# A routed FFN with session conditioning: the transposes of c on VectorE, in 32x32 blocks of 32-bit words, instead of on TensorE

## The chip, the core and the metric

The kernel runs on one core of a Trainium2 chip. The metric is the device time of one execution in microseconds (us); each kernel is timed in several runs, and their median is given. In the text and in the rows PE is TensorE (PEld its weight loads), DVE is VectorE, ACT is ScalarE, POOL is GpSimd and SP is SyncE, which here only issues DMAs.

## What is computed

The input x has 64 batches of 32 channels and 512 times, in f32. Each batch has an id of a session (0 to 7), an id of an adapter (0 to 31) and a length. A first layer conditions and adds, a second one is a linear layer with a low-rank adapter and a routed low-rank term. Cut to what matters:

```python
# layer 0: the condition, for each batch b
h   = einsum('bct,bch->bht', x * (channel < channel_counts[b]), W_sess[session[b]]) + b_sess[session[b]]
h   = gelu(h)                                    # 64 hidden values for each time
c   = einsum('bht,hs->bst', h, W2) + b2          # back to 32 rows
c   = c * (time < seq_len[b])
# layer 0: the FFN; its weight is unpacked from 4 bits, 512 x 512, f16
x1  = x + (c.astype(f16) @ W16 + bias16)
# layer 1: base weight, adapter, and then the routed FFN, of which
# everything linear is folded into products of weights made at the start
y   = x1 @ Wb.T + bb + (x1 @ A[adapter].T) @ B[adapter].T
out = x1 + y @ W.T + b + routed low-rank term of y (top 2 of 8 experts by a soft rule)
```

## The kernel before

**Tiles.** 64 batches of 32 rows make 2048 rows of 512 times. A tile is 128 rows, that is four batches; there are 16 tiles (`NT`). A quadrant (32 partitions) of a tile is one batch.

**Stages.** The start (to about 31 us) transposes and splits the weights W, multiplies them with the base weight (G), unpacks the 4-bit weight into `W16` on DVE, and loads x. From there to some 63 us PE makes the products L with the adapters' B, and the first six tiles run their first layer between these. From 65 us on a loop over n = 6 to 15 (`S_MAIN` to `NT`) does for every n one step of each part: seven of the fourteen matmuls of `main` of an older tile, the low-rank part of tile n-3 (`h_and_z`), the condition of tile n (`cond`), the FFN of tile n-1 interleaved with the transposes of x1 of tile n-2 (`ffn_and_x1`), the transposes of c of tile n (`c_transposes`), and `hidden` of tile n+1. After the loop (125 us) PE does the rest of `main` for the tiles that it hasn't reached, the routing is worked out on DVE, and `delta` adds the routed term.

**The order is written out by hand.** Every engine has its own list of calls, and they are held together by semaphores: an engine does its list in order, and a wait at the head holds all that stands behind it. f32 products that need precision are done as three f32r products of a high and a low part; ACT writes the high part (L419), DVE the low part (`lo_of`, L599).

**The way of c in one tile t,** which the change touches:
- POOL gathers the session's weights for tile t (L337) and masks the channels (L343).
- `hidden(t)`, L1114 to L1134: PE multiplies, for each of the four batches j and each half q of the times, 32 rows of x with a 32x64 weight. The result lies in bank j, half q of the times on partitions 64q to 64q+63. It waits for `s_c16` of tile t-1.
- ACT applies gelu (L486), four instructions.
- `cond(t)`, L1136: PE multiplies with W2, so that c lies in banks 0 and 1 (a half of the times each), batch j in quadrant j.
- DVE's `time_mask(t)` (L755) has made `mask16`, which is 1 where the time is under the length; `make_c(t)` (L766) adds b2, applies the mask and writes `c16` in f16, two buffers.
- PE's `c_transposes(t)` (L1154): four transposes of 128x128 f16, every fourth time in each, into half a bank (`ps_ct`). DVE's `cT_copy(t)` (L782) copies them to `cT16`, one buffer.
- `ffn_and_x1` (L1176): four matmuls with c^T as weights and `W16` as the moving operand; ACT evicts them to f16 (L419), DVE adds the bias (`f_bias`, L742) and x (`make_x1`, L747).

PE's and DVE's order around it in the loop:

```python
main(t, at + 5, 2); h_and_z(n - 3); cond(n)                       # PE
ffn_and_x1(n - 1, n - 2); c_transposes(n); hidden(n + 1)          # PE
sum_hz(n - 3); mask_h(n - 3); make_c(n); f_bias(n - 1)            # DVE
cT_copy(n); x_lo(n - 2); make_x1(n - 1); time_mask(n + 1)         # DVE
```

In every second step DVE begins with `add_main` (L791), five times in all; then come `hT_lo` and `add_z`. `A_lo` (L666) splits the adapters' A early on, `L_lo` (L662) the products L. The ids and lengths come by DMA into row 0 of `ids_i` and are copied to `ids_row` (L613); SP loads the packed weight q into `wide` (L246). SP also fetches the adapters' A for every tile (L276), and POOL the rows of L (L358) that `main` adds at L1231; the first of these gathers stands behind the gather of weights that waits for `hidden(6)`.

## Time and profile before

| what | us |
|---|---|
| median of the three timed runs | 180.38 |
| lowest and highest run | 179.27, 181.18 |
| span of the profiled execution | 177.5 |
| the profiled execution's own time beside its span | not recorded; the median lies 2.9 above the span |
| PE busy in the span | 170.4 |
| DVE busy | 128.9 |
| ACT busy | 71.5 |
| POOL busy | 67.1 |

The span goes from the first to the last instruction of the profiled execution; the timed runs hold what lies around it as well. PE's busy time counts matmuls whose ends are modelled, so it overlaps and says less than the chain of waits, which follows the last instruction back to what released it.

### The profile page before, as it was taken

Reading aid. Unit: us, or ns where it says so; the run is one execution under the profiler, and the core shown is the slowest. Engines: PE = TensorE matmul, PEld = TensorE weight load, DVE = VectorE, ACT = ScalarE, POOL = GpSimd, SP = SyncE. Lnnn points to the kernel's source line nnn. Section 1 sums busy time; section 2 is a strip of 40 time slices with the busy share of each in tenths; the row PEclk is TensorE's granted clock in tenths of the full one; section 3 lists DMA queues with packets and bytes.
Section 4 is the critical chain, followed back from the end, with each engine's and each line's share of the span. In section 5 each row is a group of like instructions: output and inputs, shape, how many; then the busy total and the mean of one; then the engine's idle time right before and its main releaser. Section 6 shows DMA issues by size and latency. Waiting matters only on the chain.

```text
span 177.5 us, 4033 instructions
## 1 busy us (share of the span) xinstructions
PE 170.4 (96%) x1333; PEld 121.0 (68%) x1333; DVE 128.9 (73%) x316; ACT 71.5 (40%) x165; POOL 67.1 (38%) x96
## 2 busy tenths in 40 slices
PE   6999999999999999799999999999999999999993
PEld 2767654665666766566776677667779868778881
DVE  4699999967497685696978777759464578866941
ACT  0481782372755363463466346634232401023000
POOL 6177822021343618744752851044042822420000
PEclk9999999999999999999999999999999999999998
DMA  3999940789376513974262356224203354662993
GB/s 104 286 297 220 286 152 7 251 224 335 120 282 204 188 52 92 285 243 146 77 177 76 100 163 182 60 65 163 59 23 130 98 182 150 199 213 108 361 360 119
DMA packets 25677, 30.36 MB, mean 171 GB/s; under 512 B 7465, under 2 KB 16809, under 8 KB 25657
## 3 DMA queue, kind: packets, MB, share of 16 engines
q1 hardware_dynamic: 21392, 18.81, 33.5%
q0 software_dynamic: 3648, 11.08, 19.6%
q10 hardware_dynamic: 616, 0.22, 0.5%
q8 instruction: 11, 0.18, 0.4%
q14 instruction: 10, 0.07, 0.1%
HBM read 19.34 MB, written 6.55 MB: 146 GB/s over the span
## 4 chain that ended last, share of the span: by engine, by line
PE 77%; DMA 9%; SPq 5%; issue 3%; DVE 2%; ACT 1%; POOL 1%; DVEq 0%; POOLq 0%
PE ps_all L1227 24%; PE ps_all L1176 7%; PE ps_all L1078 7%; PE ps_all L1201 5%; PE ps_all L1132 5%; PE ps_all L1231 4%; PE ps_all L1143 4%; DMA bb_raw<-in_L_cond_base_bias 4%; PE ps_all L1180 3%; PE ps_all L1199 3%; SPq L242 3%; DMA WT<-L_dram,idx_l 3%; PE ps_all L1154 2%; DMA x_all<-in_L_ffn_W 2%; PE ps_all L1374 2%
## 5 line engine op out<-in xcount | busy, mean ns | idle before, releaser
L1227 PE MATMUL ps_all<-G,xT_all 128*128 128x512 f32 x192 | 52.5, 406 | 0.0
L1227 PEld LDWEIGHTS ps_all<-G,xT_all 128*128 128x128 f32 x192 | 34.1, 189 | 10.4 <-issue 4.6
L337 POOL DMA_INDIRECT wsel<-in_L_cond_W_sess,idx_w x16 | 17.2, 1076 | 47.1 <-PE ps_all L1132 41.6
L599 DVE TENSOR_TENSOR xT_all<-ps_all,xT_all 128x512 fp32r<-128x512 f32 (+2 forms) x37 | 18.8, 509 | 11.9 <-ACT xT_all L419 11.3
L486 ACT ACTIVATE gel<-ps_all,bsess 128x256 f32<-128x256 f32 x64 | 25.1, 476 | 5.4 <-PE ps_all L1132 5.2
L349 POOL DMA_INDIRECT lz<-L_z_dram,idx_l x16 | 15.8, 987 | 24.3 <-PE ps_all L1214 22.8
L419 ACT ACTIVATE xT_all<-ps_all 128x512 fp32r<-128x512 f32 (+1 forms) x36 | 16.3, 455 | 14.7 <-PE ps_all L1214 8.8
L1176 PE MATMUL ps_all<-W,cT 128*128 128x512 f16 x64 | 21.2, 381 | 0.0
L358 POOL DMA_INDIRECT WT<-L_dram,idx_l x16 | 15.9, 994 | 13.7 <-PE ps_all L1231 10.2
L599 DVE TENSOR_TENSOR x_all<-x_all,ps_all 128x512 f32<-128x512 f32 (+1 forms) x24 | 14.8, 661 | 8.5 <-PE ps_all L1374 6.0
L419 ACT ACTIVATE f<-ps_all 128x512 f16<-128x512 f32 x16 | 9.5, 597 | 21.9 <-PE ps_all L1176 21.9
L1180 PE MATMUL ps_all<-ident,x_all 128*128 128x128 f32 x64 | 16.5, 273 | 0.1
L1176 PEld LDWEIGHTS ps_all<-W,cT 128*128 128x128 f16 x64 | 6.1, 97 | 10.0 <-issue 6.4
L606 DVE SCALAR_TENSOR_TENSOR c<-ps_all,b2col,mask 128x512 f16<-128x512 f32 x16 | 11.9, 746 | 0.4 <-PE ps_all L1143 0.3
L1048 PE MATMUL ps_all<-WT,Wbs 128*128 128x512 f32 x48 | 12.1, 401 | 0.1
L1078 PE MATMUL ps_all<-WT,xT_all 128*128 128x512 f32 x48 | 12.0, 399 | 0.0
L599 DVE TENSOR_TENSOR f<-f,bias 128x512 f16<-128x512 f16 x16 | 6.8, 424 | 7.0 <-ACT f L419 6.4
L1231 PE MATMUL ps_all<-WT,xT_all 128*128 128x512 f32 x32 | 10.5, 408 | 1.1 <-DMA WT<-L_dram,idx_l 1.1
L599 DVE TENSOR_TENSOR x_all<-x_all,f 128x512 f32<-128x512 f32 x16 | 11.0, 688 | 0.1
L1132 PE MATMUL ps_all<-x_all,wsel 32*64 32x256 f32 x256 | 11.0, 399 | 0.1
L419 ACT ACTIVATE hm<-ps_all 128x128 f32<-128x128 f32 x16 | 4.4, 278 | 15.6 <-PE ps_all L1201 12.0
L1048 PEld LDWEIGHTS ps_all<-WT,Wbs 128*128 128x128 f32 x48 | 8.7, 188 | 2.8 <-issue 1.0
(186 smaller groups left out, 274.0 us busy)
## 6 DMA issues: line engine op xcount, KB each, us to landing
out<-x_all SPq DMA_DIRECT2D x15, 256.0 KB, 2.9
x_all<-in_x SPq DMA_DIRECT2D x3, 1024.0 KB, 5.3
az<-AT SPq DMA_DIRECT2D x44, 64.0 KB, 2.0
Wbs<-AT SPq DMA_DIRECT2D x20, 64.0 KB
x_all<-in_L_ffn_W SPq DMA_DIRECT2D x2, 512.0 KB, 4.4
x_all<-in_L_cond_base_weight SPq DMA_DIRECT2D x4, 256.0 KB, 7.1
x_all<-in_L_cond_lora_B_w SPq DMA_DIRECT2D x4, 256.0 KB, 6.8
x_all<-in_x SPq DMA_DIRECT2D x2, 512.0 KB, 7.5
```

The costliest lines, as they stand in the source:

```text
L337: nc.gpsimd.indirect_dma_start(wsel[:, u, :], None, W_sess.rearrange("s c h -> (s c) h"), bass.IndirectOffsetOnAxis(idx_w[:, t:t + 1], 0)) ...
L358: nc.gpsimd.indirect_dma_start(L_rows[:, u, :, :].rearrange("p h d -> p (h d)").bitcast(F32), None, L_dram, bass.IndirectOffsetOnAxis(idx_ ...
L419: return nc.scalar.activation(dst, src, ACT.Copy)
L486: nc.scalar.activation(gel[:, j, :], ps[j][:, 0:TH], ACT.Gelu, bias=bsess[:, BT * t + j:BT * t + j + 1]).then_inc(s_gelu, 1)
L599: return nc.vector.tensor_tensor(o, a, bb_, op)
L1048: last = mm(G_bank[k][:, :], Wbs[:, a, j, k * P:(k + 1) * P], WT[:, c, j, :], start=j == 0 and q == 0, stop=j == KC - 1 and q == 2, skip_g ...
L1078: last = mm(ps_7[:, :], lBs[:, a, j, rows], WT[:, c, j, :], start=j == 0 and q == 0, stop=j == KC - 1 and q == 2)
L1132: last = mm(ps[j][HID * q:HID * (q + 1), 0:TH], wsel[rows, t % NW, :], x_all[rows, t, TH * q:TH * (q + 1)], start=True, stop=True, skip_gr ...
L1176: last = mm(ps_f[:, :], cT16[:, c * P:(c + 1) * P], W16[:, c, :], start=c == 0, stop=c == KC - 1)
L1180: last = nc.tensor.transpose(ps_x[:, c * P:(c + 1) * P], x_all[:, u, c * P:(c + 1) * P], ident[:, :])
L1227: mm(dst, xT_all[:, t, a * KC + j, :], G[:, c, j, :], start=i == 0, stop=False, skip_group_check=True)
L1231: last = mm(dst, xT_all[:, t, NX - 1, :], L_rows[:, t % NW, i - NP, :], start=False, stop=i == NP + 1, skip_group_check=True)
```

## The change

c is transposed by DVE, which can do that within blocks of 32x32 only. So the layout is changed until such blocks are enough. Times are taken in pairs (two f16 make one 32-bit word). `hidden` takes as half q the pairs q, q+2, q+4 and so on, thus reads x with gaps: two f32, and then two left out. `cond` puts into quadrant g of c a range of 64 columns of each of the four batches, so that a quadrant holds one range of 128 times of all four batches, and not one batch. The mask has to follow: `iota16` now holds the times in the new order, and `len16` the length of every batch less 128 times the quadrant, in pairs; DVE compares the two tensors (`time_mask`). `c_transpose(t)` then transposes `c16`, read as 128x256 words of 32 bits, into one of two buffers of `cT16`, and the FFN takes every second f16 of it as weights. PE's `c_transposes`, their half bank and DVE's `cT_copy` go. To make room in SBUF, `c16` uses one buffer (the second still holds the scales), `zsum` has two instead of three, `cz2` lies in `zall`, `ident16` goes, and `ids_i` lies in the place of q, so that SP waits for `s_row` ahead of q; ACT loads the adapter ids once more into `lora_i`.

The diff, cut to its core (the calls of `cT_copy` in DVE's list outside the loop become `c_transpose` in the same places, those of `c_transposes` on PE go):

```diff
...
-        cT16 = sb("cT16", [P, D], F16)
+        cT16 = sb("cT16", [P, 2, D], F16)
...
-        zsum = sb("zsum", [P, 3, P], F32)
+        zsum = sb("zsum", [P, 2, P], F32)
         mask16 = sb("mask16", [P, D], F16)
+        len16 = sb("len16", [P, NT, 2, BT, 2], F16)
+        quad = sb("quad", [P, 1], F32)
...
-        ident16 = sb("ident16", [P, P], F16)
-        ids_i = sb("ids_i", [P, 4, NB], I32)
+        lora_i = sb("lora_i", [1, NB], I32)
...
+        ids_i = q_i[0:1, 0:4 * NB].rearrange("p (i n) -> p i n", i=4)
...
+            sp.wait_ge(s_row, 1)
             sp.dma_start(q_i, qweight.unsqueeze(1).to_broadcast([D // 8, 2, D])).then_inc(dma["q"], 16)
...
-            nc.gpsimd.iota(iota16[:, :], pattern=[[1, D]], base=0, channel_multiplier=0,
+            nc.gpsimd.iota(iota16[:, :], pattern=[[2, 2], [0, BT], [4, C], [1, 2]], base=0, channel_multiplier=0,
...
+            act.dma_start(lora_i[:, :], row(lora_ids)).then_inc(dma["lora"], 16)
...
-            nc.vector.tensor_copy(ids_row, ids_i[0:1, :, :].rearrange("p i n -> p (i n)")).then_inc(s_row, 1)
+            nc.vector.tensor_copy(ids_row, q_i[0:1, 0:4 * NB]).then_inc(s_row, 1)
             dve.wait_ge(s_masks, 1)
-            nc.vector.tensor_copy(ident16[:, :], ident[:, :]).then_inc(s_const, 1)
...
+            link(ts_(quad[:, :], pid_f[:, 0:1], pid_f[:, 1:2], float(KC), ALU.subtract, ALU.mult))
+            for q in range(2):
+                ts_(len16[:, :, q], ids_f[:, 1, :].rearrange("p (t j) -> p t j", j=BT).unsqueeze(3).to_broadcast([P, NT, BT, 2]),
+                    quad[:, 0:1], None, ALU.subtract).then_inc(s_len, 1)
...
             def sum_hz(t):
                 dve.wait_ge(s_zlo, t + 1)
-                tt(zsum[:, t % 3, :].rearrange("p (j r) -> p j r", r=RK), ps_z(t)[:, :, 0, :],
+                if t >= 2:
+                    dve.wait_ge(s_zc, t - 1)
+                tt(zsum[:, t % 2, :].rearrange("p (j r) -> p j r", r=RK), ps_z(t)[:, :, 0, :],
...
                     dve.wait_ge(s_c16, t)
-                ts_(mask16[:, :], iota16[:, :], sel[:, 1, t:t + 1], None, ALU.is_lt).then_inc(s_mask, 1)
+                by_pair = [P, 2 * BT, C, 2]
+                tt(mask16[:, :].rearrange("p (a n e) -> p a n e", a=2 * BT, e=2),
+                   iota16[:, :].rearrange("p (a n e) -> p a n e", a=2 * BT, e=2),
+                   len16[:, t].rearrange("p q j e -> p (q j) e").unsqueeze(2).to_broadcast(by_pair), ALU.is_lt).then_inc(s_mask, 1)
...
-                if t == 1:
-                    dve.wait_ge(s_deq, 1)
-                if t >= 2:
-                    dve.wait_ge(s_ctp, t - 1)
-                stt(c16[:, t % 2, :].rearrange("p (q t) -> p q t", q=2), ps_c, b2col[:, :],
-                    mask16[:, :].rearrange("p (q t) -> p q t", q=2), ALU.add, ALU.mult).then_inc(s_c16, 1)
+                if t > 0:
+                    dve.wait_ge(s_cT, t)
+                stt(c16[:, 0, :].rearrange("p (q n) -> p q n", q=2), ps_c, b2col[:, :],
+                    mask16[:, :].rearrange("p (q n) -> p q n", q=2), ALU.add, ALU.mult).then_inc(s_c16, 1)
...
-            def cT_copy(t):
-                dve.wait_ge(s_ctp, t + 1)
-                if t > 0:
-                    dve.wait_ge(s_ffn, t)
-                nc.vector.tensor_copy(cT16[:, :], ps_ct).then_inc(s_cT, 1)
...
+            def c_transpose(t):
+
+                dve.wait_ge(s_c16, t + 1)
+                if t >= 2:
+                    dve.wait_ge(s_ffn, t - 1)
+                nc.vector.transpose(cT16[:, t % 2, :].bitcast(I32), c16[:, 0, :].bitcast(I32)).then_inc(s_cT, 1)
...
                     make_c(n)
+                    c_transpose(n)
                 if 7 <= n < 11:
                     constant_rows_of_Bstk(n - 7)
                 if n - 1 < NT:
                     f_bias(n - 1)
-                if n < NT:
-                    cT_copy(n)
...
-                pe.wait_ge(s_cT, 1)
...
-                        last = mm(ps[j][HID * q:HID * (q + 1), 0:TH], wsel[rows, t % NW, :], x_all[rows, t, TH * q:TH * (q + 1)],
+                        last = mm(ps[j][HID * q:HID * (q + 1), 0:TH].rearrange("h (m e) -> h m e", e=2), wsel[rows, t % NW, :],
+                                  x_all[rows, t, :].rearrange("c (m q e) -> c q m e", q=2, e=2)[:, q],
...
-                for j in range(BT):
+                for g in range(P // C):
                     for q in range(2):
                         half = slice(HID * q, HID * (q + 1))
-                        last = mm(ps[q][C * j:C * (j + 1), TH:D], W2s[half, :], gel[half, j, :], start=True, stop=True,
-                                  skip_group_check=True)
+                        last = mm(ps[q][C * g:C * (g + 1), TH:D].rearrange("s (j n) -> s j n", j=BT), W2s[half, :],
+                                  gel[half, :, HID * g:HID * (g + 1)], start=True, stop=True, skip_group_check=True)
                 last.then_inc(s_cond, 1)
-
-            def c_transposes(t):
-                pe.wait_ge(s_c16, t + 1)
-                if t == 0:
-                    pe.wait_ge(s_const, 3)
-                if t == 2:
-                    pe.wait_ge(s_cz, 1)
-                for c in range(KC):
-                    last = nc.tensor.transpose(ps_ct[:, c * P:(c + 1) * P],
-                                               c16[:, t % 2, :].rearrange("p (m k) -> p k m", k=KC)[:, c, :], ident16[:, :])
-                last.then_inc(s_ctp, 1)
...
-                        last = mm(ps_f[:, :], cT16[:, c * P:(c + 1) * P], W16[:, c, :], start=c == 0, stop=c == KC - 1)
+                        cT = cT16[:, t % 2, :].rearrange("p (q m e) -> p q e m", q=2, e=2)[:, c // 2, c % 2]
+                        last = mm(ps_f[:, :], cT, W16[:, c, :], start=c == 0, stop=c == KC - 1)
...
-                c_transposes(n)
...
-            pe.wait_ge(s_cT, NT)
+            pe.wait_ge(s_cz, 1)
...
```

## Rows read from the trace of the kernel before

**Rows 1.** The page: the span, and busy time of each engine.

```profile
span 177.5 us, 4033 instructions
...
PE 170.4 (96%) x1333; PEld 121.0 (68%) x1333; DVE 128.9 (73%) x316; ACT 71.5 (40%) x165; POOL 67.1 (38%) x96
```

**Rows 2.** The chain that ended last, shares of the span by line.

```profile
PE ps_all L1227 24%; PE ps_all L1176 7%; PE ps_all L1078 7%; PE ps_all L1201 5%; PE ps_all L1132 5%; PE ps_all L1231 4%; PE ps_all L1143 4%; DMA bb_raw<-in_L_cond_base_bias 4%; PE ps_all L1180 3%; PE ps_all L1199 3%; SPq L242 3%; DMA WT<-L_
```

**Rows 3.** Groups by line: busy us, mean ns, idle before.

```profile
L1154 PE MATMUL ps_all<-ident,c 128*128 128x128 f16 x64 | 6.4, 222 | 0.2
...
L782 DVE COPY cT<-ps_all 128x512 f16<-128x512 f16 x16 | 6.7, 418 | 0.3 <-PE ps_all L1154 0.3
...
L603 DVE TENSOR_SCALAR mask<-iota,sel 128x512 f16<-128x512 f16 x16 | 5.8, 366 | 0.2
```

**Rows 4.** The chain in order of time: start us, us, what.

```profile
32.61 2.97 PE ps_all L1078 x12
...
43.20 0.41 PE ps_all L1154 x4
...
95.09 0.22 PE ps_all L1154 x4
...
95.32 0.62 PE ps_all L1132 x16
...
101.01 0.22 PE ps_all L1154 x4
```

**Rows 5.** PE's timeline, 89 to 95.5 us: start us, us, what.

```profile
94.82 0.27 PE L1180 MATMUL ps_all<-ident,x_all 128*128 128x128 f32 x1
...
94.93 0.39 PE L1154 MATMUL ps_all<-ident,c 128*128 128x128 f16 x4
...
95.25 0.47 PE L1132 MATMUL ps_all<-x_all,wsel 32*64 32x256 f32 x8
```

**Rows 6.** DVE's timeline in the first 33 us.

```profile
2.62 0.28 DVE L613 CAST gel<-ids_i 1x256 f32<-1x256 int32 x1 [1.14 <-DMA ids_i<-in_itok_B]
...
8.58 0.69 DVE L599 TENSOR_TENSOR WT<-ps_all,WT 128x512 fp32r<-128x512 f32 x1 [1.26 <-ACT WT L419]
...
31.18 1.29 DVE L599 TENSOR_TENSOR AT<-ps_all,AT 128x512 fp32r<-128x512 f32 x2 [0.33 <-ACT AT L419]
```

**Rows 7.** The chain between 68 and 74 us.

```profile
68.81 4.63 DMA WT<-L_dram,idx_l
```

**Rows 8.** Groups by line, for the bounds: DVE, PEld, PE.

```profile
L599 DVE TENSOR_TENSOR f<-f,bias 128x512 f16<-128x512 f16 x16 | 6.8, 424 | 7.0 <-ACT f L419 6.4
...
L599 DVE TENSOR_TENSOR x_all<-x_all,f 128x512 f32<-128x512 f32 x16 | 11.0, 688 | 0.1
...
L671 DVE CAST xT_all<-ps_all 128x256 fp32r<-128x256 f32 x1 | 0.4, 417 | 0.0
...
L818 DVE CAST bias<-gel 128x512 f16<-128x512 int32 x1 | 1.3, 1334 | 0.0
...
L1154 PEld LDWEIGHTS ps_all<-ident,c 128*128 128x128 f16 x64 | 4.7, 116 | 2.1 <-DVE c L606 1.1
...
L1176 PEld LDWEIGHTS ps_all<-W,cT 128*128 128x128 f16 x64 | 6.1, 97 | 10.0 <-issue 6.4
...
L1015 PE MATMUL ps_all<-ident,x_all 128*128 128x128 f32 x16 | 3.7, 423 | 0.4 <-DMA x_all<-in_L_ffn_W 0.4
...
L1002 PE MATMUL ps_all<-mask 128*128 128x512 f16 x5 | 2.5, 623 | 1.5 <-DVE mask L611 1.5
```

**Rows 9.** DVE's timeline in the loop, a stage with add_main.

```profile
98.13 0.69 DVE L599 TENSOR_TENSOR x_all<-x_all,ps_all 128x512 f32<-128x512 f32 x1 [0.19 <-PE ps_all L1231]
...
99.90 0.75 DVE L606 SCALAR_TENSOR_TENSOR c<-ps_all,b2col,mask 128x512 f16<-128x512 f32 x1
...
101.57 0.42 DVE L599 TENSOR_TENSOR f<-f,bias 128x512 f16<-128x512 f16 x1 [0.93 <-ACT f L419]
```

**Rows 10.** SP's queue at the start.

```profile
5.58 0.60 SPq L246 DMA_DIRECT2D wide<-in_L_ffn_qweight  x1
```

44 lines of the change are left out of this document (20 added, 24 removed).

## The prediction

> **What bounds the kernel now.** I read the page's busy shares first: PE is busy in 170.4 of the 177.5 us of the span, DVE in 128.9 [rows 1]. PE alone is near the whole span, so a matmul taken off it should count, if it lies on the chain that ended last and if nothing else is waiting right behind. The chain by line [rows 2] has L1154, the four transposes of c for each tile, with 2% of the span, some 4 us. The groups by line [rows 3] give the operations that the change touches: 64 transposes (L1154), 16 copies of their result by DVE (L782, 418 ns) and 16 time masks (L603, 366 ns).
>
> Then the order in time. In the steady loop (tiles 7 to 15) one tile follows the other every 5.92 us: the transposes of tile 10 enter the chain at 95.09 us, those of tile 11 at 101.01 [rows 4]. The piece they hold there is 0.22 us, behind it come the 16 matmuls of `hidden` with 0.62 us [rows 4]. PE's timeline [rows 5] shows them packed: the f32 transpose of x1 starts at 94.82, the c transposes at 94.93, `hidden` at 95.25. PE had no gap there, so in the loop PE's own work sets the pace. That is where the gain must come from.
>
> **The change, part by part.**
>
> *The 64 transposes leave PE.* The chain has 15 pieces of them, all but tile 6's. In the loop a piece is 0.22 us, four streams of 128 columns: nine tiles, 9 x 0.22 = 1.98 us. PE's timeline has 0.32 us from the first c transpose to `hidden` [rows 5]. I count only 0.22, since the other 0.1 us is the change over to small tiles with weights of their own, and `hidden` keeps that whatever stands ahead of it. In the early stages the pieces are larger, 0.35 to 0.41 us (43.20 us is one, [rows 4]), because PE came from a wait. Taking 0.30 for tiles 0 and 1, 0.35 for 2 and 3, 0.22 for 4 and 5: 1.74 us.
>
> *What takes part of that back, early.* Between 31.2 and 32.5 us DVE is short of time: it sat idle only 0.33 us before the two splits at 31.18, which end at 32.47, and PE's first product L(0), which needs them, starts at 32.61 [rows 4, 6]. Two masks stand ahead of these splits, and each becomes about 0.06 us dearer (below). If PE comes 0.30 us earlier, L(0) waits for DVE about 0.07 us. That leaves 1.67 us for the early stages.
>
> *Tile 6 gives nothing.* When `hidden(6)` has ended, POOL starts its gathers, and the first gather of L's rows, issued at 68.81 us, takes 4.63 us to land, at 73.44; the chain goes through it, so PE waits [rows 7]. Everything before `hidden(6)` moves this string forward, so the 1.67 us are kept; the transposes of tile 6 lie beside it, and PE only waits longer. Sum: 1.67 + 1.98 = 3.65, say 3.6 us.
>
> *The transposes come to DVE, its copies go.* DVE does one instruction of 128x256 words for each tile in place of a copy of 128x512 f16 from PSUM of 418 ns [rows 3]. No row shows a transpose on DVE. The nearest are the 32-bit cast over 128x256 (417 ns) and, as the dearest pattern in the trace, the strided cast L818 (1334 ns) [rows 8]. I take 0.42, the row with the same count of words. Its place is better than the copy's: it stands right behind `make_c`, and there DVE now idles 0.93 us until ACT has evicted f [rows 9]. 0.42 fits, also 0.85 would; 1.33 wouldn't.
>
> *The time mask* turns from a tensor with a scalar (366 ns) into two tensors, one of them read in pairs with a broadcast above them. Bounds: 424 ns, the f16 sum of two tensors, and 688 ns, a sum of 512 elements with f32 in it [rows 8]. So +0.06 or +0.32 us a tile on DVE. I take 0.06, as all three operands are f16 and neighbours lie side by side. In the loop the tight place is the stage with `add_main`: DVE was idle 0.19 us ahead of it at 98.13, then works without a gap to `make_c`, which ends at 100.65 [rows 9], and PE asks for c at about 100.85 (the chain's 101.01, less the 0.16 by which PE's timeline has such a start earlier, 94.93 for 95.09 [rows 4, 5]). After the change DVE is ahead by the copy's 0.4 us, of which I count half, as its next step waits for ACT; the stage is 0.22 shorter and the mask 0.06 longer. The 0.19 us shrinks to some 0.1. With a mask of 0.69 us `add_main` is 0.1 late, and PE's 0.2 us of slack still takes it; the dear mask costs only early, where the two masks ahead of L(0) then make 0.6 us: the sum is 3.0.
>
> The Trainium skill ("Vector Engine (DVE) Microarchitecture Reference", Performance modes) has a two-source f16 operation run at two results a cycle when every operand steps by one in its innermost dimension, and two elements are enough there; a single element repeated runs at one. By that rule the pair layout takes the 424 ns of the row and the sum stays 3.6; without it the sum would be 3.0. No row here shows such a pattern.
>
> *`hidden` reads x in pairs.* Its moving operand takes 8 of every 16 bytes. No moving read with such a gap is in the trace. Bounds: nothing, and twice the 0.62 us of the 16 matmuls. For a weight operand there is a row: the c transposes load f16 with an 8-byte step in 116 ns, where the packed c^T takes 97 [rows 8]. The weight loads of the FFN will take the 4-byte step, between these two, and they lie behind 0.32 us of streaming for each pair of matmuls: nothing. For `hidden` I take nothing, since two neighbours are read each time and four row groups share the array, so each streams at less than one column a cycle.
>
> The Trainium skill ("SBUF — State Buffer", the note on cachelines) says that a 16-byte line read at least twice in a row keeps full bandwidth. `hidden` now reads each line twice, which by the rule costs nothing; but the weight load above also takes two elements of each line and was 20% dearer (116 against 97 ns). By the rule the sum is 3.6, by that row 1.6 (the second rival).
>
> *The rest.* `cond` writes the same number of columns to unbroken places and reads runs of 64: nothing. The wait on c16 passes from the transposes to `hidden(n+1)`, which had it already. The second buffer of c^T loosens a wait. The wait of `sum_hz` on `s_zc` names an instruction just ahead on DVE, behind it stands the idle time for ACT: nothing. SP waits for `ids_row` before the load of q; that copy is done at 2.90 us [rows 6], and SP issues q at 5.58 [rows 10]: nothing. ACT issues one DMA more at the start, while it has no data. DVE's two operations for the lengths fall into 1.26 us of idle time before 8.58 [rows 6].
>
> Against the profiled execution: span 177.5 - 3.6 = 173.9 us. The profile gives the span alone; the median of the timed runs is 180.38, 2.9 more. I leave that distance as it is: 180.4 - 3.6 = **176.8 us**. One per cent, about what a measurement of this kernel can tell from no change, is 1.8 us.
>
> **The rivals.**
> 1. *Pairs cost bandwidth in full (slower).* If a moving read of half of each line goes at half speed, the 16 matmuls of `hidden` take 1.24 us in place of 0.62, on PE and on the chain in 15 of 16 tiles: +9.3 - 3.6 = +5.7, 186.1 us. It is slower than before from a surcharge of 39% (0.24 us a tile) on. For it: the first transposes (L1015), whose weights step by 16 bytes, take 423 ns, later ones of the same shape 270 [rows 5, 8]. Against it: these ran in the first 10 us, where the 128x512 f16 fillers, with nothing strided, take 623 ns [rows 8]; so that row tells little about strides. Chance 0.12.
> 2. *Pairs cost a little.* 20% as the weight load: 0.12 x 16 = 2.0 us, 180.4 - 1.6 = 178.8. Chance 0.12.
> 3. *DVE becomes the bound.* The transpose costs 1.33 us. It overruns the 0.93 us of idle time by 0.4, which the missing copy gives back but for about 0.1 us in each of the five stages with `add_main` (0.5 in all), and it makes L(0) 0.9 us late, with PE behind it: -3.6 + 1.4 = -2.2, 178.2. It decides from 0.93 us on. For it: DVE has no gap ahead of L(0) but 0.33 us [rows 6]. Against it: the count of words. Chance 0.06.
> 4. *The waits are only handed on.* PE waits for c at `hidden` where it now waits at the transposes, and the gain is gone wherever DVE's string (z copy, sum, mask, c) sets the time. In the loop c is ready 0.2 us before PE asks [rows 5, 9], and both ends hang on the same matmul, so nothing there shrinks. If that slack is in truth nil the loop keeps its 5.92: only the early 1.7 us stay, 178.7. Chance 0.05.
>
> **How the numbers follow.** Forecast 0.65. The range reaches from 175.6 (all 15 pieces at the full time that the chain gives them, 4.1 us, and 0.7 us for the scatter of a median, as the three runs lie between 179.27 and 181.18) to 179.0, which takes in rivals 2 to 4; only rival 1 lies outside. Faster by over 1%: the forecast and half of rivals 2 to 4, 0.76; within 1%: 0.12; slower: 0.12.
>
> **What would show it.** No L1154 on PE; the loop's period down from 5.92 to 5.70 us; the 16 matmuls of `hidden` still 0.62 us; DVE's transpose near 0.42 and the mask near 0.42 us; L(0) at about 32.4; the wait for L's rows 0.2 longer; the tail from `hidden(15)` on unchanged. I am wrong if `hidden` is over 0.65 us, if the loop's period is other than 5.65 to 5.75, or if PE waits for DVE in the loop.

## The result, and the profile after

| | before | after |
|---|---|---|
| median, us (runs) | 180.2 (20) | 179.0 (20) |
| lowest run, us | 179.27 | 178.17 |
| span of the profiled execution, us | 177.5 | 178.3 |

The ratio after to before is 0.9936 (95% interval 0.9912 to 0.9959): 1.15 us or 0.6% faster. The forecast was 3.6 us, to 176.8 us. In every run that lists both, the time is 1.7 to 1.8 us above the span. So the profiled execution of before belongs to a run of about 179.3, its fastest kind, and that of after (180.09 us) to one of its slower ones; I compare stretches of the traces, not spans. The mean granted clock splits the 20 runs of after: 12 have 0.996 or more and a median of 178.48 us, 8 have 0.991 or less. Three of these 8 (181.70, 183.45 and 189.65 us) are slow runs, over 1.5% above the kernel's fastest, which no ratio in this document counts; the other five have a median of 179.86 us. Of the 112 runs of before that were timed beside the experiments below only 4 are at 0.991 or less.

The page of after: span, busy time, the granted clock in 40 slices, and the chain by engine and line.

```profile
span 178.3 us, 3920 instructions
...
PE 169.6 (95%) x1269; PEld 117.4 (66%) x1269; DVE 134.1 (75%) x318; ACT 70.6 (40%) x165; POOL 69.6 (39%) x96
...
PEclk9999999999999999969999999999999999999999
...
PE 70%; DVE 18%; issue 3%; DMA 3%; ACT 2%; POOL 1%; ACTq 0%; DVEq 0%; POOLq 0%
```

Beside [rows 1]: PE lost the 64 transposes but only 0.8 us of busy time, and its busy share fell. DVE has 5.2 us more; 2.0 of them are a single cast, which no term of the forecast had. One slice has the clock at 0.6, and DVE holds 18% of the chain.

The groups by line, beside [rows 3, 8] (busy us, mean ns, idle before). The first line is `hidden` before, all others are of after.

```profile
L1132 PE MATMUL ps_all<-x_all,wsel 32*64 32x256 f32 x256 | 11.0, 399 | 0.1
...
L1143 PE MATMUL ps_all<-x_all,wsel 32*64 32x256 f32 x256 | 11.4, 408 | 0.8 <-DVE zsum L604 0.4 <-DVE c L611 0.3
...
L795 DVE STREAM_TRANSPOSE cT<-c 128x256 int32<-128x256 int32 x16 | 7.1, 441 | 0.3
...
L604 DVE TENSOR_TENSOR mask<-iota,len 128x512 f16<-128x512 f16 x16 | 6.7, 421 | 0.2
...
L330 POOL IOTA iota<- 128x512 f16 x1 | 3.0, 3038 | 0.2 <-POOL m L317 0.2
...
L623 DVE CAST pid_f<-pid_i 128x4 f32<-128x4 int32 x1 | 2.5, 2525 | 0.0
```

Two are what was forecast: 0.44 for the transpose (0.42), 0.42 for the mask (0.42). A matmul of `hidden` takes 408 ns in the mean, 399 before, and `hidden` waits 0.7 us for DVE in all, where it didn't before. The last two were in no term: GpSimd's constant, which now has a pattern of four levels, and a tiny cast on DVE of 128x4.

**Where the time went, stretch by stretch** (start of `hidden(t)` on PE's timeline, L1132 before, L1143 after; us):

| stretch | before | after | difference | forecast |
|---|---|---|---|---|
| to the start of L(0) | 32.61 | 33.40 | +0.79 | -0.23 |
| L(0) to hidden(2) | 4.49 | 4.13 | -0.36 | -0.30 |
| hidden(2) to hidden(5) | 19.24 | 18.60 | -0.64 | -0.92 |
| hidden(5) to hidden(6) | 7.98 | 8.16 | +0.18 | -0.22 |
| hidden(6) to hidden(8) | 13.12 | 14.63 | +1.51 | -0.22 |
| hidden(8) to hidden(15) | 41.47 | 40.74 | -0.73 | -1.54 |
| hidden(15) to the end | 58.59 | 58.64 | +0.05 | -0.22 |

Only the second stretch came as forecast. The rows behind the others, in order. The start, DVE's timeline and POOL's:

```profile
3.07 0.51 DVE L608 TENSOR_SCALAR pid_i<-pid_i 128x1 int32<-128x1 int32 x3
3.62 2.52 DVE L623 CAST pid_f<-pid_i 128x4 f32<-128x4 int32 x1
6.18 0.15 DVE L608 TENSOR_SCALAR q_shift<-pid_i 128x1 int32<-128x1 int32 x1
```

```profile
3.08 3.04 POOL L330 IOTA iota<- 128x512 f16 x1 [0.17 <-POOL m L317]
6.08 0.53 POOL L332 MEMSET xT_all<- 128x512 f32 x1
```

The cast needs nothing of the iota, yet it ends with it, at 6.14. The Trainium skill ("SBUF — State Buffer", Who interferes with whom) says that a VectorE cast in a two-port mode and a GpSimd instruction exclude each other for the whole instruction, whichever starts first; the trace agrees, 2.52 us here against 0.58 in a run with a short iota (no row shows the cast's mode). The three operations ahead of the cast, of one column each, weren't held: 0.51 us.

The waits of PE from the middle on, in its timeline (in brackets idle time and releaser); the last line is before's wait for the same rows:

```profile
32.71 0.66 PE L1103 MATMUL ps_all<-ident,x_all 128*128 128x128 f32 x4 [0.22 <-DVE AT L604]
...
43.73 0.71 PE L1143 MATMUL ps_all<-x_all,wsel 32*64 32x256 f32 x16 [0.16 <-DVE c L611]
...
64.29 0.72 PE L1143 MATMUL ps_all<-x_all,wsel 32*64 32x256 f32 x16 [0.45 <-DVE zsum L604]
...
73.78 0.73 PE L1233 MATMUL ps_all<-WT,xT_all 128*128 128x512 f32 x2 [1.69 <-DMA WT<-L_dram,idx_l]
...
73.48 0.73 PE L1231 MATMUL ps_all<-WT,xT_all 128*128 128x512 f32 x2 [1.09 <-DMA WT<-L_dram,idx_l]
```

`hidden(6)` waits for z's sum; under the transposes this wait was hidden. DVE's timelines show `add_z` and that sum, first before, then after:

```profile
63.67 0.20 DVE L599 TENSOR_TENSOR zall<-zsum,ps_all 128x48 f32<-128x48 f32 x1
63.79 0.28 DVE L599 TENSOR_TENSOR zsum<-ps_all,hm 128x128 f32<-128x128 f32 x1
```

```profile
63.44 0.20 DVE L604 TENSOR_TENSOR zall<-zsum,ps_all 128x48 f32<-128x48 f32 x1
63.75 0.29 DVE L604 TENSOR_TENSOR zsum<-ps_all,hm 128x128 f32<-128x128 f32 x1
```

In both kernels `hidden(6)` starts 0.25 us after the sum has ended. But the sum starts 0.12 us after `add_z` did before, and 0.31 us after it now: with two buffers for `zsum` it waits until `add_z` is done.

The wait for L's rows was 1.09 us before and is 1.69. GpSimd issues their gather behind that of the session's weights, which takes longer now (before, then after):

```profile
65.89 0.94 POOL L337 DMA_INDIRECT wsel<-in_L_cond_W_sess,idx_w  x1 [4.69 <-PE ps_all L1132]
```

```profile
65.89 1.16 POOL L341 DMA_INDIRECT wsel<-in_L_cond_W_sess,idx_w  x1 [4.89 <-PE ps_all L1143]
```

The gather of L's rows starts 4.73 us after `hidden(6)` did, and 4.49 before. And then, windows of all engines (PEclk is the first number behind the engines):

```profile
70.00:75.00 5.00, 3.31 (x33) 2.41 (x17) 2.54 (x5) 2.45 (x7) 3.92 (x5) 1.00 0.80 249
75.00:79.00 4.00, 4.00 (x36) 1.90 (x39) 2.95 (x8) 0.36 (x2) 1.73 (x2) 0.57 0.81 215
79.00:84.00 5.00, 5.00 (x55) 3.52 (x56) 3.44 (x9) 2.91 (x8) 2.45 (x3) 1.00 0.56 184
```

Behind the wait TensorE runs near the lower of its two levels (1.2 instead of 2.4 GHz) for some 3.5 us. From L1233 to `hidden(8)` after takes 5.14 us, a1 below, at full clock, 3.61: the fall costs 1.5 us.

### The profile page after: what moved, and what is told of

Its sections match the earlier page's. It is cut to its first block, busy times and chain, and to the rows that moved or that the text cites. A ratio compares the mean times of both kernels' runs of the same rounds, so it can differ in the third digit from the quotient of the medians.

```text
span 178.3 us, 3920 instructions
## 1 busy us (share of the span) xinstructions
PE 169.6 (95%) x1269; PEld 117.4 (66%) x1269; DVE 134.1 (75%) x318; ACT 70.6 (40%) x165; POOL 69.6 (39%) x96
## 4 chain that ended last, share of the span: by engine, by line
PE 70%; DVE 18%; issue 3%; DMA 3%; ACT 2%; POOL 1%; ACTq 0%; DVEq 0%; POOLq 0%
PE ps_all L1229 24%; PE ps_all L1178 7%; PE ps_all L1090 7%; PE ps_all L1143 5%; PE ps_all L1203 4%; PE ps_all L1233 4%; PE ps_all L1155 4%; PE ps_all L1182 3%; PE ps_all L1201 3%; DMA WT<-L_dram,idx_l 3%; PE ps_all L1369 2%; DVE xT_all L604 2%; DVE f L604 2%; DVE pid_f L623 1%; ACT xT_all L423 1%
## 5 line engine op out<-in xcount | busy, mean ns | idle before, releaser
L1178 PE MATMUL ps_all<-W,cT 128*128 128x512 f16 x64 | 22.1, 393 | 0.0
L1182 PE MATMUL ps_all<-ident,x_all 128*128 128x128 f32 x64 | 17.0, 280 | 0.2 <-DVE x_all L604 0.2
L1143 PE MATMUL ps_all<-x_all,wsel 32*64 32x256 f32 x256 | 11.4, 408 | 0.8 <-DVE zsum L604 0.4
L1233 PE MATMUL ps_all<-WT,xT_all 128*128 128x512 f32 x32 | 10.5, 408 | 1.7 <-DMA WT<-L_dram,idx_l 1.7
L1155 PE MATMUL ps_all<-gel,W2s 64*32 64x256 f32 x256 | 11.0, 403 | 0.0
```

The costliest lines, as they stand in the source:

```text
L1143: last = mm(ps[j][HID * q:HID * (q + 1), 0:TH].rearrange("h (m e) -> h m e", e=2), wsel[rows, t % NW, :], x_all[rows, t, :].rearrange("c ( ...
L1155: last = mm(ps[q][C * g:C * (g + 1), TH:D].rearrange("s (j n) -> s j n", j=BT), W2s[half, :], gel[half, :, HID * g:HID * (g + 1)], start=T ...
L1178: last = mm(ps_f[:, :], cT, W16[:, c, :], start=c == 0, stop=c == KC - 1)
L1182: last = nc.tensor.transpose(ps_x[:, c * P:(c + 1) * P], x_all[:, u, c * P:(c + 1) * P], ident[:, :])
L1233: last = mm(dst, xT_all[:, t, NX - 1, :], L_rows[:, t % NW, i - NP, :], start=False, stop=i == NP + 1, skip_group_check=True)
```

## The experiments

Eighteen kernels ran. Medians, and ratios to runs of before that were timed together with them:

| run | what | median, us (runs) | ratio (95% interval) |
|---|---|---|---|
| a1_plain_iota | after, old constant | 177.74 (6) | 0.9891 (0.9843 to 0.9940) |
| a2_spread_iota | after, constant in two steps | 178.22 (6) | 0.9895 (0.9848 to 0.9943) |
| b1_pairs | before, hidden in pairs | 180.14 (10) | 1.0009 (0.9977 to 1.0041) |
| b2_iota | before, new constant | 180.35 (10) | 1.0000 (0.9970 to 1.0029) |
| d1_six | after, main 6 + 1 | 179.51 (12) | 0.9934 (0.9895 to 0.9974) |
| d2_order | after, wait on c last | 178.51 (12) | 0.9928 (0.9898 to 0.9958) |
| d3_Lfirst | after, L rows first | 183.50 (7) | 1.0161 (1.0109 to 1.0212) |
| c4_before_Lfirst | before, L rows first | 181.11 (12) | 1.0043 (1.0006 to 1.0079) |
| f1_late | after, L pieces late | 181.48 (12) | 1.0033 (0.9995 to 1.0071) |
| f2_before_late | before, L pieces late | 180.71 (12) | 1.0030 (0.9996 to 1.0065) |
| f3_best | after, five edits | 179.00 (12) | 0.9920 (0.9882 to 0.9958) |
| f4_before_best | before, four of them | 179.71 (12) | 0.9992 (0.9960 to 1.0023) |
| g1_no_late | after, four edits | 178.06 (6) | 0.9885 (0.9838 to 0.9932) |
| g2_late_evict | f3, eviction late too | 177.81 (6) | 0.9840 (0.9791 to 0.9888) |
| g3_before_late_evict | before, bias early, L pieces and eviction late | 178.31 (7) | 0.9894 (0.9860 to 0.9929) |
| g4_before_bb | before, bias early | 179.04 (10) | 0.9952 (0.9923 to 0.9982) |
| h1_gap_all | g2, copies in the idle time | 176.99 (6) | 0.9804 (0.9761 to 0.9847) |
| h2_gap | after, only such copies | 178.09 (6) | 0.9871 (0.9830 to 0.9913) |

**1. Pairs, and the constant.**

a1 (its columns then belong to other times than its masks):

```diff
-nc.gpsimd.iota(iota16[:, :], pattern=[[2, 2], [0, BT], [4, C], [1, 2]], base=0, channel_multiplier=0,
+nc.gpsimd.iota(iota16[:, :], pattern=[[1, D]], base=0, channel_multiplier=0,
```

> The changed kernel, but POOL's iota counts straight through 512 times, as before the change (so the mask compares the wrong times; all durations stay). Theory 1, the start: the iota in four levels takes 3.04 us on POOL where the plain one took 0.60, and DVE's small cast L623 is held until it ends (2.52 us for 0.48), so DVE's string sets the start of L(0), 33.40 for 32.61 us. Then here the iota takes 0.6, the cast 0.5, L(0) starts at about 32.3, and the kernel is 1.1 us faster than the changed one: about 1.8 us (1.0%) under the kernel before. Theory 2, the start is slow through other parts of the change (more DVE operations ahead of the first split, the extra DMA on ACT): L(0) stays above 33.0 and the time is that of the changed kernel, 0.6% under before.

a2 gets the same numbers from an iota of 128 and two DVE copies in front of the first mask:

```diff
+nc.gpsimd.iota(times[:, :], pattern=[[1, P]], base=0, channel_multiplier=0, ...)
+for q in range(2):      # VectorE, before time_mask(0)
+    tensor_copy(iota16[:, TH*q:TH*(q+1)] as (j n e), times as (n q e)[:, q], broadcast over j)
```

> The changed kernel with the same result: POOL counts 0 to 127 in a plain row, and two copies of DVE, ahead of the first mask at about 20 us, spread it over the 512 places. Theory 1 of the start: as with the plain iota, less two copies of some 0.25 us each on DVE, which is without a gap from there to L(0): L(0) at about 32.8, 1.2 to 1.6 us under the kernel before in the time. Theory 2: no better than the changed kernel, 0.6% under before, or worse by the two copies.

b1 and b2 put one part of the change alone into the kernel before: pairs in `hidden`'s moving operand, and the four-level iota.

> The kernel before, with one edit: hidden reads x in pairs, two numbers of every four (so its columns stand for other times than the mask and the FFN take them for; the work is the same). Theory 1: the gaps cost nothing, the 16 matmuls take 0.62 us as before, and the time is that of before within 0.3%. Theory 2, the gaps cost bandwidth: 0.64 us or more up to 1.24 for the 16 matmuls, 0.3 to 9 us over the kernel before.

> The kernel before, with the one edit that POOL's iota counts in the four-level order of the change (so the mask compares other times; durations stay). Theory 1 of the start: the iota takes 3.0 us, the cast of the partition numbers on DVE (L619) is held to some 2.4 us in place of 0.48, DVE's string reaches L(0) about 1 us later, and the kernel is 0.7 to 1.1 us slower than before. Theory 2, the long iota is hidden as POOL has nothing to do then: no difference.

b1's groups by line settle rivals 1 and 2:

```profile
L1132 PE MATMUL ps_all<-x_all,wsel 32*64 32x256 f32 x256 | 11.3, 408 | 0.7 <-issue 0.6
```

The kernel's time is unchanged within its interval: reading half of each 16 bytes, both elements in a row, costs neither the 100% nor the 20% of the rivals. The Trainium skill's rule ("SBUF — State Buffer", the note on cachelines), that a line read twice keeps its bandwidth, is borne out but for 2%: 408 ns against the 399 of before. In the loop this shows: from `hidden(8)` to `hidden(15)` b1 takes 41.72 us, before 41.47, thus 0.03 to 0.04 us more for a stage.

The constant is less clear. POOL's iota takes 0.56 us in a1 and DVE's cast 0.58:

```profile
3.13 0.56 POOL L330 IOTA iota<- 128x512 f16 x1 [0.17 <-POOL m L317]
```

```profile
3.60 0.58 DVE L623 CAST pid_f<-pid_i 128x4 f32<-128x4 int32 x1
```

L(0) started at 32.85 in a1 and 34.35 in b2, against 33.40 and 32.61. a1's median is 1.3 us under after's, but the intervals of the ratios overlap, and b2 is no slower than before, which I had expected. What stands beside it is a DMA: the 2 KB of the base bias, for which PE waits at L1098. They land 6.87 us after their issue in before's profile, but 7.10 in a1, 7.65 in c4 and 8.49 in b1:

```profile
19.05 8.49 DMA bb_raw<-in_L_cond_base_bias
```

Before's profile was one in which they came early: in b1, c4 and f2, kernels with before's start and constant, L(0) is at 34.80, 33.91 and 33.05 us. So this DMA can be as late as the iota makes DVE, and the iota costs only what is over it. That is inferred from one profile of each kernel; no run separates the two in the medians.

**2. The loop and the wait for L's rows.** d1, and d2, which puts `pe.wait_ge(s_c16, t)` behind the three others in `hidden`:

```diff
-                if n > S_MAIN:
-                    main(t, at, 5)
-                else:
-                    main(t, 3, 2)
+                main(t, 3 if n == S_MAIN else at, 3 if n == S_MAIN else 6)
                 h_transpose(n - 4)
                 h_to_z(n - 5)
-                main(t, at + 5, 2)
+                main(t, at + 6, 1)
```

> The kernel after, with TensorE's main pieces split 6 and 1 around h_transpose and h_to_z instead of 5 and 2; nothing else is changed. Theory (the wait for the gelu): in every second stage of the kernel after, the five main pieces end before ScalarE's gelu of the tile four back, and TensorE stands 0.14 us longer (1.75 against 1.61 us from the five pieces' line to the next main piece). One more piece of 0.3 us or so in front of h_transpose covers this: from hidden(8) to hidden(15) the time falls from about 40.9 us (7 periods of 5.84) by 4 x 0.14 = 0.6 to about 40.3, and the kernel's time falls by 0.6 us. Rival (TensorE isn't held there but is full): the interval stays at 40.7 to 40.9 and the time within 0.2 us. Rival (the piece is missing behind h_to_z, where it covered the wait for z of hidden's neighbours): a new idle row before h_and_z, and the interval no shorter.

> The kernel after, with the waits of hidden(t) in another order: those on hT_lo, z's copy and z's sum first, the one on c last; nothing else is changed. Theory (the waits are worked off one after another once c is there): hidden starts 0.25 us after c ends in the kernel after (101.94 to 102.19), where the transposes of the kernel before started 0.05 us after it (43.15 to 43.20). With c's wait last it starts about 0.1 us after c, where c comes last; seven stages of the loop gain up to 0.15 us each, and the time falls by up to 1 us. Rival (the distance is the latency of the semaphore and of the weight load that goes ahead): 0.25 us stays, and the time is the same within 0.2 us.

Before, a stage of the loop takes 5.92 us (one of seven 5.98). After, three of the seven take 5.72 to 5.73 and four 5.87 to 5.94, as a rule in turn. PE's timeline of after, a stage of each kind:

```profile
85.28 1.45 PE L1229 MATMUL ps_all<-G,xT_all 128*128 128x512 f32 x5
86.61 0.30 PE L1210 MATMUL ps_all<-ident,hm 128*128 128x128 f32 x1
86.74 0.38 PE L1216 MATMUL ps_all<-lz,xT_all 128*128 128x64 f32 x2
86.95 0.70 PE L1233 MATMUL ps_all<-WT,xT_all 128*128 128x512 f32 x2
...
91.17 1.43 PE L1229 MATMUL ps_all<-G,xT_all 128*128 128x512 f32 x5
92.44 0.27 PE L1210 MATMUL ps_all<-ident,hm 128*128 128x128 f32 x1
92.47 0.39 PE L1216 MATMUL ps_all<-lz,xT_all 128*128 128x64 f32 x2
92.69 0.71 PE L1229 MATMUL ps_all<-G,xT_all 128*128 128x512 f32 x2
```

and ACT's gelu in the first of them:

```profile
85.62 1.57 ACT L491 ACTIVATE gel<-ps_all,bsess 128x256 f32<-128x256 f32 x4
```

In the first, 1.67 us go by up to the next main piece, in the second 1.52: `h_transpose` (L1210) waits in every second stage for one gelu more, in the first of these for the second of ACT's four (over at 86.47 us, the transpose starts at 86.61), in the other for the first only. With 6 + 1, all stages but one take 5.71 to 5.75 us; `hidden(8)` to `hidden(15)` is 40.26 instead of 40.74. So the gelu wait is shown, and it is worth 0.5 us. Yet the kernel's median is no better, since the same edit moved a piece of L ahead of `h_transpose` in the stage that waits for L's rows, and this wait grew (1.69 us in after):

```profile
74.20 0.50 PE L1233 MATMUL ps_all<-WT,xT_all 128*128 128x512 f32 x1 [2.42 <-DMA WT<-L_dram,idx_l]
```

In 9 of its 12 runs the clock was 0.99 or less (the six of them that the ratio counts have a median of 179.51), in 3 it was 0.999 or 1 (178.12). d2 did not move the start of `hidden` (still 0.16 us behind c where it waits), nor the alternation: the theory of the order of waits fell.

d3 and c4 exchange the gathers on POOL:

```diff
             for n in range(NT + 4):
+                if n == S_MAIN:          # waits for the stores of L, then gather_L(0), gather_L(1)
+                    ...
                 if n + NW < NT:
                     gather_w(n + NW)
```

> The kernel after, with GpSimd's gathers of the L rows 0 and 1 issued ahead of the gather of w of that stage instead of behind it; nothing else is changed. Theory (the wait for the L rows is where the early tiles' gain is lost, 1.7 us in the kernel after against 1.1 before): the rows land 1 us or more sooner, TensorE's wait in front of the first h_transpose's neighbour falls from 1.7 us to under 0.5, and the time falls by 1.0 to 1.7 us; if TensorE's granted clock falls in the profile of the kernel after because of this wait, the clock is 0.99 or more in all runs. Rival (the gathers aren't ready sooner, as they themselves wait for what the L rows are made of): wait and time as in the kernel after. Rival (the gather of w now comes late): the wait only moves to the tile that w is for.

> The kernel before, with the same exchange of the gathers of L rows 0 and 1 and of w. Theory: its wait of 1.1 us for the L rows goes, and the time falls by 0.6 to 1.1 us, that is, less than in the kernel after by the 0.6 us that the change had put into this wait. Rival (order of issue doesn't matter): 180.0 us as before.

Both got slower, d3 by 1.6% and c4 by 0.4%. What PE waits for now stands at the matmuls with the A's (`az`), which SP fetches at the same time; PE's timelines of c4 and d3:

```profile
69.73 0.60 PE L1201 MATMUL ps_all<-az,xT_all 128*128 128x256 f32 x3 [1.62 <-issue]
```

```profile
74.28 0.98 PE L1203 MATMUL ps_all<-az,xT_all 128*128 128x256 f32 x3 [4.01 <-issue]
```

The profile names no releaser here ("issue"); that it is az's DMA, displaced by L's, is inferred from f1 below, where the same line waits with az named.

**3. The L pieces behind cond.** f1 and f2 move batch 0's two L pieces (they are those of tile 0's `main`):

```diff
                 h_to_z(n - 5)
-                main(t, at + 5, 2)
+                if n != S_MAIN + 1:
+                    main(t, at + 5, 2)
                 h_and_z(n - 3)
                 cond(n)
+                if n == S_MAIN + 1:
+                    main(t, at + 5, 2)
```

> The kernel after, with the two L pieces of batch 0 (the pair that waits for the gathered L rows) moved in TensorE's order behind h_and_z and cond of the same stage; no DMA moves. Theory (the early gain is lost in this wait): 1.9 us of other matmuls now stand in front of the wait of 1.5 to 1.7 us, so the wait goes or is under 0.2 us, and the time falls by 1.3 to 1.7 us, to about 177 us; the granted clock, which fell behind this wait in the profiled run of the kernel after, stays at 0.99 or more in each run. Rival (what stands behind is late too): az, z's sum or the gelu isn't there 1.5 us sooner, the wait moves to h_and_z or cond, and the time falls by under 0.5 us. Rival (the output bank comes free late): the main pieces of batch 1 wait for the eviction of batch 0 in the next stage.

> The kernel before with the same move of batch 0's two L pieces. Its wait is 1.1 us, so it gains less by 0.4 to 0.6 us: 0.9 to 1.1 us, to about 179 us. If the theory holds that the change's early gain ran into this wait, the step from this kernel to the kernel after with the same move is 1.8 to 2.2 us (1.2 as before and 0.5 more), and not 1.2. Rival (the wait isn't where the gain was lost): the step stays at 1.2 us.

f3 adds to f1 the constant of a2, the wait order of d2, 6 + 1 from the next stage on, and the bias's DMA directly behind `load_lB(0)`; f4 is before with all but the constant.

> The kernel after with everything that the runs so far point to: the constant of times as 128 numbers of GpSimd spread by two VectorE copies; the 2 KB load of the base bias issued on SP's queue ahead of the wait and the large loads that it stood behind; hidden's wait on c last; batch 0's two L pieces behind cond; and from the stage after that one on, the main pieces split 6 and 1. Expected: 0.8 us at the start, 1.5 from the L rows' wait, 0.4 in the loop: 179.0 - 2.7 = about 176.3 us, with the loop's stages at 5.73 us each. Rival (start bound by something else than iota and bias): 177.0.

> The kernel before with all of these but the spread of the constant, which it doesn't need. It is the control: what is the change itself worth, once the waits that took its gain are gone? Theory (the change removes 15 x 0.22 to 0.35 us of TensorE work, which then all counts, less 0.12 us of hidden's start per stage): 2.3 to 2.8 us above the kernel after with the same edits, so 178.8 or so. Rival (the change gives only half of it whatever stands around): 1.2 us above, 177.5.

None of the four gained what I expected. PE's timeline of f1 and DVE's of f2 show two strings right behind the one removed:

```profile
74.26 0.60 PE L1203 MATMUL ps_all<-az,xT_all 128*128 128x256 f32 x3 [1.36 <-DMA az<-AT]
...
80.49 0.72 PE L1143 MATMUL ps_all<-x_all,wsel 32*64 32x256 f32 x16 [0.96 <-DVE c L611]
```

```profile
75.24 0.69 DVE L599 TENSOR_TENSOR x_all<-x_all,ps_all 128x512 f32<-128x512 f32 x1 [2.03 <-PE ps_all L1231]
...
76.93 0.74 DVE L606 SCALAR_TENSOR_TENSOR c<-ps_all,b2col,mask 128x512 f16<-128x512 f32 x1
```

DVE's `add_main` of tile 0 waits 2.03 us for the moved pieces, and c(7) stands behind it in the same queue. az is the other string. f4 tells also that 6 + 1 brings before nothing: its stages stay at 5.91 to 5.95 us, so the gelu wait appears only where the transposes are gone.

**4. The eviction moved too, and controls.** g2 and g3 put `add_main(0)` behind `make_c(7)` (and, in g2, its transpose) on DVE; g1 leaves the L pieces in place; g4 is before with the early bias alone.

> The kernel after with the spread constant, the early load of the base bias, hidden's wait on c last, and main split 6 and 1 from the stage behind the wait for the L rows on; batch 0's L pieces stand where they stood. Expected from the parts: 179.0, less 0.8 at the start (iota), 0.4 (bias), 0.3 in the loop: about 177.5 us, with stages of 5.73 us in the loop and the L rows' wait at 1.5 to 1.7 us. Rival (the start's gain only lengthens the wait for the L rows, since these come by DMAs of their own pace): the wait is 2 us or more, the granted clock falls behind it, and the time is 178.5 or more.

> The same with batch 0's two L pieces behind cond and, new, VectorE's eviction of batch 0 behind c and its transpose of that stage. Theory (the moved pieces gained nothing in the run before, as c stood in VectorE's queue behind the eviction that waits for them): no wait of hidden(8) for c, where it was 0.96 to 1.23 us; 1 us or more under the kernel without the late pieces, so 176.5. Rival (az is late by itself, 1.36 and 1.83 us in the two profiles with late pieces): the wait for az stays, the granted clock falls behind it, and the time is that of the kernel without late pieces or more.

> The kernel before with the early load of the base bias, batch 0's two L pieces behind cond and the eviction behind c. Theory: the wait of 1.09 us for the L rows and the one of 1.22 us for c both go; about 1 us under the kernel before with the early bias alone, so 178.8 us. Rival (az late): no better than that one.

> The kernel before with the early load of the base bias alone, which scattered from 25.3 to 28.2 us in the profiles and is waited for in most: 0.3 to 0.6 us under before and less scatter, so 179.6 us. It is the control for the first kernel of this call: the change's own worth, with its iota, wait order and split put right, is their difference, 2.1 us expected.

The wait for c is gone in both, as expected; g3 is 0.7 us under g4. g2 is only 0.25 us under g1, where 1 us or more was expected, and the intervals of these two ratios overlap. The rival holds in part: az is waited for (0.69 us in g2, 1.92 in g3). g4 gains 0.9 us for one moved line, more than expected. But g1 is only 1.0 us under g4 where I expected 2.1. PE's timelines show why; L(0) of g1 and of g4:

```profile
33.23 3.00 PE L1094 MATMUL ps_all<-WT,xT_all 128*128 128x512 f32 x12
```

```profile
32.49 3.00 PE L1078 MATMUL ps_all<-WT,xT_all 128*128 128x512 f32 x12
```

My two copies (g1's DVE timeline: L766, at 21.19, 0.70 us for both) stand in DVE's unbroken queue ahead of L(0). h1 is g2 with these copies behind the lengths' operations, in front of idle time (0.68 us in g1); h2 is after with that alone:

```diff
+            dve.wait_ge(s_bbz, 1)
+            for q in range(2):   # right behind len16
+                ...              # the two copies
```

> The version with all edits (late L pieces and eviction of batch 0, early bias, hidden's wait on c last, split 6 and 1), with the two copies that spread the constant moved from VectorE's chain at 21 us into its idle time at 7.8 to 8.5 us. Theory (the place of the copies cost their 0.70 us): L(0) starts at about 32.6 us, as in the kernel before with the early bias, instead of 33.4; the time is 0.3 to 0.7 us under g2_late_evict's 177.8, so about 177.3 us. Rival (the waits for az and the L rows, which come by DMA, swallow it): L(0) is earlier, hidden(8) is not, and the time stays at 177.8.

> The kernel after with only this: the constant made as 128 numbers by GpSimd and spread by two VectorE copies at 7.8 to 8.5 us. Theory (the constant's cost goes in full): 177.7 us, as the run with the plain constant, 1.3 us under after. Rival (the gap isn't wide enough, or the wait for the L rows swallows the gain and the clock falls behind it): 178.2 to 178.6 us.

```profile
32.48 2.96 PE L1097 MATMUL ps_all<-WT,xT_all 128*128 128x512 f32 x12
```

In h1, L(0) is where g4 has it. In both, DVE's two splits (`AT`) that L(0) needs end at the same time, h1's 32.33 and g4's 32.35 us; in all twenty traces L(0) starts 0.14 to 0.15 us after them:

```profile
31.05 1.28 DVE L605 TENSOR_TENSOR AT<-ps_all,AT 128x512 fp32r<-128x512 f32 x2
```

```profile
31.06 1.29 DVE L599 TENSOR_TENSOR AT<-ps_all,AT 128x512 fp32r<-128x512 f32 x2
```

h1's median is 176.99 us; the four of its six runs with the clock at 0.998 or more have 176.5, and on these four its ratio rests, 1.5 to 2.4% under before: the version to keep, of those tried. h2 has 178.09, between its two expectations; in its profile L(0) is still at 33.32, as PE waits 1.11 us for the bias.

## Why the prediction was wrong

**What held.** DVE's transpose and mask at their forecast sizes, next to no cost of pairs (`hidden` 0.64 us, forecast 0.62), and 0.36 + 0.64 us won from L(0) to `hidden(5)` of 1.22 forecast. What tiles 2 and 3 lack went into the wait for c, the mechanism of rival 4: `hidden(3)` starts 0.15 us after c has ended (43.58, 43.73), where the transposes had started 0.06 us after it (43.14, 43.20). The mask's 421 ns, beside the 424 of a plain f16 sum, agree with the Trainium skill's rule on pairs in f16 operations ("Vector Engine (DVE) Microarchitecture Reference", Performance modes). The chief term, PE's 0.22 us a tile in the loop, was right in size once a second wait was out of the way: 5.92 to 5.73 us in d1, which is the 0.22 less the 0.03 of the pairs.

**What failed, step by step.**
1. *"The rest": the constant was not priced.* The text named seven small edits as nothing and left out the one that GpSimd does. 2.4 us more on GpSimd hold DVE's cast (2.52 us instead of 0.48 to 0.58), and DVE's queue then runs without a gap to L(0): +0.79 us in the traces. What it costs a median isn't settled: -1.3 us for a1 with overlapping intervals (0.8 between the runs of a1 and after at full clock), nothing for b2.
2. *"What takes part of that back, early": DVE short of time ahead of L(0), taken as 0.07.* L(0) is at 32.48 in h1 and 32.49 in g4: the whole 0.30 of tile 0 is gone, not 0.07. DVE sets that time, in both kernels: PE's 0.30 us less was no gain as long as DVE's splits end when they did.
3. *Tile 5's 0.22, and "the wait of `sum_hz` on `s_zc` ...: nothing".* `hidden(6)` waits for z's sum (0.29 to 0.45 us in the changed kernels); the transposes had stood in that wait, and in before too the sum set the time. The stretch is 0.18 to 0.26 us longer than before, not shorter, and most of that is the new wait: the sum starts 0.30 to 0.31 us after `add_z` in all changed kernels, 0.12 to 0.18 in the others. No run takes this wait out alone.
4. *"Tile 6 gives nothing", and what was won before it is kept.* The string behind `hidden(6)` doesn't move with it as a rigid piece. PE resumes 9.16 us after its start in before, 9.04 in g4, 9.28 in a1, 9.49 in after, and 9.56 and 9.65 in g2 and h1, where it waits for az instead. Part of it the change lengthened itself: the gather of the session's weights takes GpSimd 1.13 to 1.18 us at this place in all changed kernels, 0.94 to 1.07 in the others, and L's rows are asked for 4.69 to 4.74 us after `hidden(6)`, not 4.47 to 4.62. Why it takes longer beside DVE's new operations stays open. How long the rows then take to land overlaps: 4.51 to 5.03 us with the change, 4.44 to 4.63 without it. L's rows and az are in flight at the same time (from 72 to 74 us the DMA engines are 92 and 99% busy in f3 and h1); whichever PE is made not to wait for, the other is there (c4, d3, f1, g2, g3). The 0.22 of tile 7 is there behind the wait for L's rows (3.59 to 3.67 us up to `hidden(8)` in the changed kernels at full clock, 3.81 to 3.96 in the others), but the later start takes it back: from `hidden(6)` to `hidden(8)` they take 12.89 to 13.39 and 12.85 to 13.24 us. Where the string is 9.5 us and more, 0.3 to 0.5 us of what was won before are gone too.
5. *The clock.* The forecast asked of the longer wait only its own 0.2 us. Behind 1.69 us of idle TensorE the granted clock fell and cost 1.5 us in the profiled run; 8 of 20 runs show a lower mean clock, and the median of the five of them that count is 1.4 us above the others. At full clock after has 178.48 us, so the clock's share of the miss is 0.5 us in the median; 1.9 us are missing without it.
6. *Loop: "PE had no gap there, so PE's own work sets the pace", 7 x 0.22 = 1.54.* Behind PE's work stood the gelu, 0.15 us late in every second stage once the transposes went: 0.73 us measured, 1.21 in d1, 1.28 in h1; the pairs take some 0.2 of the rest. Rival 4 had named the mechanism (a wait that is only handed on), but for c, which isn't waited for in the loop: in after `hidden` starts 0.21 to 0.31 us after c there, and 0.15 where it waits for c, so c is the next wait by 0.06 us.
7. *The tail's 0.22 (tile 15)* did not come: 58.59 and 58.64 us. The prediction contradicted itself here: its nine tiles count tile 15, whose transposes stand behind `hidden(15)`, and its list of signs has the tail from there on unchanged.

Steps 2, 3, 4, 6 and 7 are losses of the change itself. h1 against g3, which has its edits as far as the kernel before takes them, is the best measure of its worth: 176.99 against 178.31, 1.3 us, or 1.8 with the four runs of h1 at full clock. The intervals of the two ratios leave 0.6 to 2.6 us. So about half of the 3.6 us was not found in this kernel, with any of the repairs tried.

**What stays open.** What the clock asks for: it fell after idle times of 1.36 (f1), 1.69 (after, h1), 1.83 (f3), 2.42 (d1) and 4.01 us (d3), not after 1.49 (a1) or 1.62 us (a2, c4), but not after 1.69 (b1) or 1.92 us (g3) either; all seven runs of g3 have 0.998 or more. The idle time alone doesn't decide. And az: no kernel here moved its DMAs, so that they are held by L's rows is an inference from d3 and c4, not shown.

## What to carry to other kernels

Before a matmul's time is taken off the sum, list for the next instruction behind it every wait that it has, with the time at which each was last fulfilled: work that is removed had been standing in those waits, and the gain ends at the latest of them. Price each wait that the diff adds in the same way, also one for the instruction just ahead (here 0.2 us). When two DMA strings and an in-order VectorE queue end within 1 us of each other, removing one wait shows the next; edits must come together (L pieces and eviction) or they lose. Price each instruction that the diff touches on the idle engines too: a constant built once, on an engine with nothing to do, reached PE through a cast that ended only with it.

## What the runs showed of the hardware

- GpSimd's iota over 128x512 f16: 0.56 to 0.60 us with one level in its pattern, 3.04 with four; 0.24 for 128 numbers.
- VectorE's stream transpose of 128x256 32-bit words: 441 ns, near the cast of that size (417). The Trainium skill ("Vector Engine (DVE) Microarchitecture Reference", The reshape front-end and per-opcode configuration) has it sustain one element a cycle and lane, and the trace agrees in so far as the transpose costs no more than 24 ns over the cast.
- A DMA of 2 KB issued behind megabytes landed 6.6 to 9.5 us after its issue, in otherwise equal programs; issued 11 us earlier it is no longer waited for, and before gains 0.5% (0.9952).
- TensorE's granted clock can fall behind a single wait of 1.7 us: it did in the profile of after, 8 of whose 20 runs have a lower mean clock, and the stretch from L1233 to `hidden(8)` then takes 5.14 instead of 3.61 us.
- A read of TensorE's moving operand by two f32 of every four: 408 ns a matmul, 399 without gaps.
